# Attention phase of a two-layer kernel: context-mean products and table turns at other places, a batch's last value products in one slot, high parts behind both exponentials

## What was changed

The middle and summary products move from slot 5 of steps 9 and 11 to slot 5 of steps -1 and 0; the copy of the means that feeds them goes from slot 5 to slot 4 of step -1. The turns of table and centroids move from slots 1 and 2 of step -1 to slots 5 and 7 of step -2, with their high and low halves. Statistics of the third and fourth chunk of x move one slot and five slots ahead. The second value product of the last head group runs in slot 4 beside the first. ScalarE makes the high part of queries and keys after both exponentials of slot 3 instead of between them. The amount of arithmetic is unchanged.

```diff
-MIDDLE_STEP, SUMMARY_STEP = 9, 11
+MIDDLE_STEP, SUMMARY_STEP = -1, 0
...
+        table_turns = {(-2, 5): 0, (-2, 7): 1}
+        table_lows = {(-2, 6): 0, (-1, 0): 1}
...
             if j == 7:
                 return [(k + 1, 0, st) for st in range(ST)]
-            return [(k, 1 + j // 2, j % 2)] if j < 6 else []
+            if j == 4:
+                return [(k, 3, st) for st in range(ST)]
+            return [(k, 1 + j // 2, j % 2)] if j < 4 else []
...
-                if k == -1 and j in (1, 2):
-                    if j == 1:
+                if (k, j) in table_turns:
+                    half = table_turns[k, j]
+                    if half == 0:
                         pe.wait_ge(s["rows_in"], 32)
                         pe.wait_ge(s["proj_cols"], 2)
                     for kk in range(TABLE_K):
-                        mm = pe.transpose(table_cuts[2 * j - 2][0][:, kk * P:(kk + 1) * P], rows[:, kk, 2 - j::C], t["ident"][:])
+                        mm = pe.transpose(table_cuts[2 * half][0][:, kk * P:(kk + 1) * P], rows[:, kk, 1 - half::C], t["ident"][:])
...
-                if k == -1 and j == 5:
+                if k == -1 and j == 4:
                     act.wait_ge(s["mean_mm"], 1)
...
                     if on(b):
                         exponent(b, 2 * i)
+                    if on(b):
+                        exponent(b, 2 * i + 1)
                     if j == 3 and on(k + 4):
                         part_high(k + 4)
-                    if on(b):
-                        exponent(b, 2 * i + 1)
...
-                if k == -2 and j == 6:
+                if k == -2 and j == 5:
                     take_stats(2)
                 if k == -1 and j == 1:
                     take_shift(2)
-                if k == -1 and j == 6:
                     take_stats(3)
...
-                if k == -1 and j in (2, 3):
-                    for i, (src, dst) in list(enumerate(table_cuts))[2 * j - 4:2 * j - 2]:
+                if (k, j) in table_lows:
+                    for i, (src, dst) in list(enumerate(table_cuts))[2 * table_lows[k, j]:2 * table_lows[k, j] + 2]:
```

More of the change, by code:

```diff
@@ L590, in late @@
                     act.activation(proj_cols[:, i].rearrange("p c d -> p (c d)"), scores_t[:, i], ACT.Copy).then_inc(s["proj_cols"], 1)
-                if k == -1 and j == 5:
+                if k == -1 and j == 4:
                     act.wait_ge(s["mean_mm"], 1)
                     act.activation(mean_t[:].rearrange("p c b -> p (c b)"), all_sums[:, 0:C * NB], ACT.Copy).then_inc(s["mean_t"], 1)
-                if k == -1 and j in (1, 2):
-                    for i, (src, dst) in list(enumerate(table_cuts))[2 * j - 2:2 * j]:
+                if (k, j) in table_turns:
+                    for i, (src, dst) in list(enumerate(table_cuts))[2 * table_turns[k, j]:2 * table_turns[k, j] + 2]:
                         act.wait_ge(s["table_turned"], i + 1)
```

## The computation

```python
# layer 0 attention, 16 batches of 128 x 256, 16 heads of 8
q = Wq @ layernorm(x) + bq;  k = Wk @ ctx + bk;  v = Wv @ ctx + bv
dot = mask * (q.T @ k) / sqrt(8) - (1 - mask) * 1e6      # 256 x 256 for each head
x = x + (softmax(dot) * mask) @ v
# layer 1 "attention": a decayed scan over ctx, projected, averaged over time
states = scan(K * s + (ctx @ W_in.T + b_in))
summary = mean(states @ W_out.T + b_out)                 # one row of 256 for each batch
y = layernorm(x + summary)
# layer 1 feed-forward uses a table: down_embed (512 x 256); layer 0 uses centroids (16 x 256)
```

## Where the time went without the edit

| what | value |
|---|---|
| time, median of 3 runs (lowest to highest) | 760.47 us (759.42 to 764.4) |
| the profiled execution's own time; its span | 760.08 us; 758.3 us |
| busy share of the span: PE, DVE, ACT, POOL | 90%, 73%, 59%, 37% |
| maxima turned by TensorE (line 408), start in steps -2, -1, 0, 1, 2 | 40.96, 59.97, 74.26, 89.04, 102.74 us |
| the same in steps 8 to 11 | 185.33, 200.89, 215.90, 230.74 us |
| window 144 to 158 us: PE, DVE, ACT busy of 14 us | 10.76, 12.89, 13.22 us |
| waits from 75 to 255 us: TensorE's weight loads for scores on DVE maxima | 57.8 us in 85 waits |

### Its profile

One profiled execution on the slowest core, in us unless ns is written; L12 is line 12 of the kernel. 1 busy time (PEld: TensorE's weight loads), 2 busy tenths in 40 slices (PEclk: granted clock), 3 DMA queues, 4 the chain that ended last, 5 costly groups with the idle time before them and its releaser, 6 DMA issues.

```text
span 758.3 us, 14800 instructions
## 1 busy us (share of the span) xinstructions
PE 679.2 (90%) x5653; PEld 408.5 (54%) x5653; DVE 553.6 (73%) x1170; ACT 447.2 (59%) x810; POOL 284.1 (37%) x234
## 2 busy tenths in 40 slices
PE   3877877777878859999999999999999999999998
PEld 2643333323333325766766676666665565666665
DVE  5579889989899747544599469946963986748654
ACT  2117799899786858755765676576463524434332
POOL 3000135445330015544487438644741533122111
PEclk9999999999899988999999999999999999999999
DMA  4722343343321022001000100010000000000000
GB/s 143 223 62 61 105 122 116 94 129 108 102 63 45 21 108 67 1 2 50 1 1 2 49 1 1 1 50 1 1 1 1 1 1 29 1 29 1 29 1 29
DMA packets 38926, 35.12 MB, mean 46 GB/s; under 512 B 6180, under 2 KB 34376, under 8 KB 38728
## 3 DMA queue, kind: packets, MB, share of 16 engines
q1 hardware_dynamic: 38856, 34.17, 14.9%
HBM read 25.49 MB, written 8.68 MB: 45 GB/s over the span
## 4 chain that ended last, share of the span: by engine, by line
PE 57%; DVE 3%; ACT 1%; issue 1%; POOL 0%; DVEq 0%; ACTq 0%; POOLq 0%
PE ps_h L1182 17%; PE ps_o L1201 17%; PE ps_h L1233 6%; PE ps_o L1262 4%; PE ps_o L1291 3%; PE ps_turn L1233 2%; PE ps_turn L1276 2%; PE ps_side L1216 1%; PE ps_turn L1283 1%; PE ps_turn L1145 1%; PE ps_o L1197 1%; POOL rstd L1942 0%; DVE w L1721 0%; DVE w L1737 0%; PE ps_side L1158 0%
## 5 line engine op out<-in xcount | busy, mean ns | idle before, releaser
L685 DVE TENSOR_REDUCE neg_max<-scores 128x2 f32<-128x512 f32 x256 | 161.8, 681 | 24.3 <-PE scores L352 23.6
L1882 POOL TENSOR_TENSOR hidden<-act_h,hidden 128x512 f16<-128x512 f32 (+1 forms) x100 | 120.3, 1203 | 119.6 <-ACT hidden L1422 119.3
L562 ACT ACTIVATE probs<-scores_t 128x512 f32<-128x512 f32 x256 | 139.3, 601 | 36.5 <-PE scores_t L368 33.6
L1201 PE MATMUL ps_o<-w,hidden 128*128 128x256 f16 x1056 | 131.6, 273 | 0.0
L1182 PE MATMUL ps_h<-x_t,w 128*128 128x512 f16 x528 | 128.3, 379 | 0.0
L1615 DVE TENSOR_TENSOR act_h<-act_h,gates 128x512 f32<-128x512 f32 x88 | 71.5, 813 | 67.6 <-ACT act_h L1411 64.8
L1201 PEld LDWEIGHTS ps_o<-w,hidden 128*128 128x128 f16 x1056 | 103.2, 98 | 24.9
L1411 ACT ACTIVATE act_h<-ps_h,b 128x512 f32<-128x512 f32 x88 | 60.8, 691 | 85.7 <-PE ps_h L1182 85.0
L400 PE MATMUL sums<-probs,v_wide 128*32 128x256 f32 x1024 | 82.6, 409 | 9.5 <-ACT probs L562 9.3
L352 PE MATMUL scores<-stack 25*128 25x256 f16 x512 | 55.7, 298 | 32.0 <-DVE neg_max L685 26.4
L1888 POOL TENSOR_TENSOR hidden<-act_h,hidden 128x512 f16<-128x512 f32 x32 | 39.8, 1243 | 115.4 <-ACT hidden L1443 115.4
(11 more groups left out here) (211 smaller groups left out, 1108.1 us busy)
## 6 DMA issues: line engine op xcount, KB each, us to landing
parts_room<-part SPq DMA_DIRECT2D x48, 128.0 KB, 2.0
stack<-parts_room SPq DMA_DIRECT2D x64, 96.0 KB
stage<-in_L_ffn_routed_w_dram SPq DMA_DIRECT2D x8, 704.0 KB, 4.3
x<-in_x_dram SPq DMA_DIRECT2D x4, 512.0 KB, 8.2
context<-in_ctx_dram SPq DMA_DIRECT2D x4, 512.0 KB, 7.0
summary<-summary_room SPq DMA_DIRECT2D x1, 2048.0 KB, 7.5
out_dram<-x SPq DMA_DIRECT2D x8, 256.0 KB, 2.2
stage<-in_L_ffn_gate_w_dram SPq DMA_DIRECT2D x4, 256.0 KB, 3.2
```

The lines of the kernel that those rows point to most:

```text
L562: act.activation(probs[:, (4 * n + g) % 3, r], scores_t[:, (16 * n + u) % 3, :].rearrange("p (s t) -> p s t", s=ST), ACT.Exp, scale=HD ** ...
L685: dve.tensor_reduce(neg_max[:, n % 2, at:at + ST], scores[:, score_bank(n, u), :].rearrange("p (s t) -> p s t", s=ST), AX.X, ALU.max, nega ...
L1201: mm = pe.matmul(ps_o[:, q // 2, q % 2, :], hidden[0:rows, n % BUFS, a, q * P:(q + 1) * P], rhs, start=(i == 0 and k == 0 and q % 2 == 0), ...
L1882: pool.tensor_tensor(hidden[0:rows, n % BUFS, 1], act_h[0:rows, n % BUFS], hidden[0:rows, n % BUFS, 0], ALU.subtract).then_inc(s["h_low"], 1)
```

## Timing with the edit

Run time went up by 0.72%.

The kernel after took 766.59 us (median of 10 runs, 764.52 to 771.44) against 760.39 us before in the same comparison: a ratio of 1.0072, 95% interval 1.0048 to 1.0095, or 5.5 us by the ratio. The profiled executions differ by more: the one after took 771.44 us, the longest of its ten, at a span of 769.7 us, against 760.08 and 758.3 us before. So ratios, not this pair of traces, give the sizes, and the traces show where the time goes.

A forecast was written before the change was run, and what follows sets the result against it. VectorE was taken to set the pace with TensorE in the attention phase of about 275 us. Sum: 760.5 + 6.6 - 1.7 - 1.85 - 1.05 - 0.5 = 762.0 us, range 756 to 767.

The forecast's parts named there:

- the late high part: Attention steps 0 to 11: high part behind slot 3's second exponential makes VectorE wait, 12 x 0.55 = 6.6 us more.
- one exponential more, 0.55 us, paid in full by VectorE in twelve steps: Slot 3, steps 0 to 11: VectorE runs without a gap into its next maxima, so each step pays about 0.55 us.
- Lead-in, middle and summary products: Lead-in and steps 9 and 11: moved turns, statistics and products were to give 4.6 us less.
- 1.7 us of the lead-in: Lead-in: 2.8 us gained by moved table turns, low halves and statistics, less 1.1 us for the summary product; net 1.7 us.
- 2.9 us of the steps that lose the two products: Step 9 loses the middle product, 1.85 us less; step 11 loses the summary, 1.05 us less.
- the summary product, summed at 1.1 us: Step 0: the summary product placed there was to cost 1.1 us of the lead-in's 2.8 us gain.
- Joined value products: Slots 4 and 5: earlier value products free TensorE, but scores wait for VectorE; only about 0.5 us less, at the last batch.

## Looking back

### Why the prediction was right, and where its terms were not

The kernel took 766.59 us after the change and 760.39 us before. I had forecast 762 us, between 756 and 767, and most likely a change of under 1%: the measured time is inside, near the upper end, and the change is +0.72% (0.48 to 0.95%). The direction was right, but by the ratio the change costs 5.5 us where the sum had 1.5 us. Nearly all of the 4.0 us between them is one term, the late high part.

**Main cause.** ScalarE now makes the high part of queries and keys one exponential later, and VectorE, which makes the low part next in its order, waits for it. With this one move undone, the rest of the change took 755.92 us, 4.9 us less than the kernel before by the ratio; the move costs 10.3 us on top of it, and made alone in the kernel before it cost 16.2 us. With the high part still late but the low part behind VectorE's next maximum, the kernel took 755.72 us. So it is VectorE's wait in program order, not ScalarE's order.

**The late high part: predicted 6.6 us, measured 10.3 us.** The step "one exponential more, 0.55 us, paid in full by VectorE in twelve steps" was right as a mechanism: the trace after shows VectorE idle for 0.63 us ahead of the low part, 9.4 us in 12 waits (1.6 us in 4 waits before). The term stopped at VectorE. With the exponentials earlier and the maxima later, TensorE's idle time of 0.73 and 0.38 us on either side of the value products became one piece of 1.17 us, and TensorE then worked in part at its lower level of 1.2 GHz: pairs of score matmuls of 0.39 instead of 0.28 us, and a granted clock of 0.82 to 0.89 in steps 3 to 6 where it was 1.00. With the gap filled by matmuls that nobody reads and VectorE's wait left as it was, the granted clock was back at 1.00 from 116 to 186 us and the kernel took 761.75 us, 5.4 us less. So about 5 us of the 10.3 are the wait, somewhat less than the 6.6 us of the sum, and about 5 us are TensorE's level, for which I had no term. The joined value products are not what brings that level: they are in the kernel of 755.92 us too, whose steps 2 to 8 have a granted clock of 1.00, and with the late high part alone and those products apart it was 0.76 from 102 to 130 us. Why the late high part costs 5.9 us more alone than in company is open. The Trainium skill, page "TensorE: Matmul & The Clock Gate", section "A second HAM failure mode: psum-queue depth-cycling", describes another kernel, with bf16 matmuls, whose short idles between groups of matmuls make the clock swing between its two levels. The trace after agrees: score pairs of 0.28 and of 0.39 us follow each other within a step, with idles of 0.15 to 1.17 us between groups.

**Lead-in, middle and summary products: predicted 4.6 us less, measured 6.3 us less when made alone.** I had split this into 1.7 us of the lead-in and 2.9 us of the steps that lose the two products. The first half was wrong: with these moves alone, the maxima of step 0 were turned at 75.15 us, 0.9 us later than before. The exponentials begin 3.9 us earlier in the trace after, but the middle product stands behind them, runs at the lower level (3.0 us from first to last, 1.8 us in the old place), and ScalarE waits 3.62 us behind it. By the value products of step 0 the moves were 0.48 us ahead, and the summary product, summed at 1.1 us, turned that into 0.90 us behind. The second half was too small: steps 9 to 12 took 52.55 us instead of 58.01 us, 5.5 us less. The steps that held the products lost 3.1 us, near the 2.9 us of the sum; the two steps behind them lost 2.3 us, and in those the granted clock was 0.77 and 0.86 before and 1.00 without the products. That these 2.3 us are the products' is not shown, as the same two steps took 1.4 and 0.4 us less than before also with both products in their old place and only the last value products joined.

**Joined value products: predicted 0.5 us less, measured 3.0 us less when made alone.** That they slow nothing was right: 758.25 us against 761.77 us, and ordinary steps stayed at 13.8 us with a granted clock of 1.00, all but one. The gain lies mostly in two steps that were long before, at a granted clock below 1.00, so it need not be the products' own. On top of the lead-in's moves it was not there at all: 755.92 us with the joined products, 755.01 us without.

**Why the total still fitted.** In company, everything but the late high part gave 4.9 us less, and the sum had 1.7 + 1.85 + 1.05 + 0.5 = 5.1 us. That this agrees is in part luck, as the lead-in, summed at 1.7 us less, gained nothing. The late high part gave 10.3 us more where the sum had 6.6 us, and nothing made that good: 766.59 us is inside the range only because its upper end stood 5 us above the forecast, 0.4 us above the measured time. The parts do not simply add up either: alone they come to 2.13 - 0.39 - 0.83 = 0.91%, together to 0.72%.

### What to carry to other kernels

Where an engine runs in program order and sets the pace, what matters is not whether a producer has slack on average but whether the consumer's next instruction already stands at the semaphore: before, 0.14 us of idle time ahead of the low part said that 0.55 us more would be paid at once. The cure is as cheap as the fault, to put one independent instruction of the consumer ahead of the wait: it gave back 11.3 us and left the producer where it was. And price a new wait on the pacing engine twice when it joins TensorE's idle time into one longer piece: here 4.9 us for the wait, and 5.4 us for the matmuls behind it at the lower level.

### What the runs showed of the hardware that was not expected

- Useless matmuls saved time. Forty-eight of them, four in each of twelve steps at 1.04 us a group, made the kernel 5.4 us faster; they fell into TensorE's idle gap, and the granted clock was 1.00 in ordinary steps.
- The clock fell with little change in TensorE's idle time. Around the value products of step 5 TensorE stood 1.17 us in one piece where it had stood 0.73 and 0.38 us in two. It was busy for 11.8 of 15.3 us in a step whose granted clock was 0.89, and for 10.5 of 13.7 us in the same step before, at 1.00. One idle piece is not the only thing that lowers the clock, though: single steps at 0.88 to 0.90 stand also in the kernel before (step 1, 14.78 us), with only the value products joined (step 3, 14.44 us) and with only the lead-in moves (step 2, 15.10 us).
- The granted clock of the profile does not show every slow stretch. From 41 to 60 us before, it reads 1.00, though four value-row matmuls there took 1.22 us and the same four took 0.71 us in step 5. In the trace of the change without its late high part, the like stretch reads 0.50, with the same 1.22 us. The durations of like matmuls are the better witness in the lead-in.
- Two short products in the middle of the phase, of 1.8 and 1.6 us on TensorE, made their own two steps 3.1 us longer together, at granted clocks of 1.00.
